# Scattering edge logits of a graph layer into two tables instead of one, with the order of splits, unpacking and softmax changed

### What does this kernel compute?

```
h    = maximum(layernorm(x), 0)
feat = [h[src], h[dst]]                                  # 8704 x 2048
e    = relu(feat @ W + b)       # W_hh: edges 0..255, W_oo: 256..1535, W_ho: 1536..8703
logit = e @ W_a + b_a
alpha = softmax of logit over the edges with the same dst
z    = segment_sum(alpha * h[src], dst)
out  = x + relu([h, z] @ W_n + b_n)                      # W_hn for nodes 0..127, W_on for the rest
```

### What was edited?

Five things change. (1) ho and oo get a second table each: even tiles are scattered into the one, odd tiles into the other, each with a semaphore of its own, and a scatter waits for the one two tiles before it. The two are joined by an elementwise maximum when they are loaded. For that the fifth slot of `gath` is no longer used by oo tiles. Five tables are filled beforehand, and four of these fills go behind weight chunks 4 and 5 in SP's queue. SP also loads the odd oo table. (2) GpSimd's turn is written as rows of tile n, scatter of tile n - 4, which is the same order; rows wait for the logit of the tile that had the slot. (3) In VectorE's program the splits of chunks 24 to 33 stand ahead of the tiles of their step, unpacking of the parts 2 and 3 moves from between chunks 27 to 28 to between chunks 34 to 36, there are 10 one-hot buffers, and a batch stands ahead of a step's last tile. The hh logits are scattered at turn 54, and the hh table loaded at turn 55. (4) The oo part of the softmax is done block by block: join, row maximum, bias and exponential of a block of 128 rows; two blocks ahead of the products. (5) The lower part of G's last quarter moves between these blocks.

```diff
-HOTS = 8
+HOTS = 10
-TILES_OO = [2, 2, 3, 2, 2, 3, 2, 3]
-TILES_HH = [2, 2, 3, 2, 2, 3, 2, 3]
-TILES_TOP = [1, 1, 1, 2, 1, 1, 1, 2]
-TILES_G = [3, 2, 3, 2, 3, 2, 3]
-HOTS_HH = [4, 4, 4, 5, 4, 5, 0, 0]
+TILES_OO = [2, 2, 3, 2, 3, 2, 3, 2]
+TILES_HH = [2, 3, 2, 3, 2, 3, 2, 3]
+TILES_TOP = [1, 2, 0, 2, 1, 2, 0, 2]
+TILES_G = [3, 2, 3, 2, 3, 2, 2]
+HOTS_HH = [3, 4, 4, 4, 5, 4, 0, 0]
-OO_RUNS = (0, 2, 4, 6, 8)
-HH_AT = 46
+OO_RUNS = (0, 3, 6, 8)
+OO_SLOTS = (1, 2, 3, 0)
+LAG = 4
+HH_AT = 54
...
+SLOT_OF = [n % SLOTS if n < T_HO else OO_SLOTS[(n - T_HO) % 4] for n in range(T_NODE)]
+def done_before(n):
+    return max(m for m in range(n) if SLOT_OF[m] == SLOT_OF[n]) + 1
...
-    pair_tab = {k: dram(f"pairs_{k}", (N * N, 1)) for k in ("ho", "oo", "hh")}
+    pair_tab = {k: dram(f"pairs_{k}", (N * N, 1)) for k in ("ho", "oo", "hh", "ho_odd", "oo_odd")}
...
+            clear("ho")
             for c in range(RAW, CHUNKS):
                 sp.wait_ge(s_wused, c - RAW + 1)
                 sp.dma_start(raw[:, c % RAW], w_chunks[c]).then_inc(s_raw[c % RAW], 16)
+                if c < RAW + 2:
+                    for kind in (("ho_odd", "oo"), ("oo_odd", "hh"))[c - RAW]:
+                        clear(kind)
+            sp.wait_ge(s_scat[1], 16 * (T_NODE // 2))
+            sp.wait_ge(s_logit, T_NODE)
+            sp.dma_start(oo_odd, pair_tab["oo_odd"].rearrange("(b p n) o -> p b (n o)", p=P, n=N)).then_inc(s_tab_odd, 16)
...
+            for n, b in enumerate(ORDER):
+                act.wait_ge(s_peak, n + 2)
+                nc.scalar.activation(peak[:, 7, b:b + 1], peak[:, 6, b:b + 1], ACT.Exp).then_inc(s_exp, 1)
+                nc.scalar.activation(tab_sb[1][:, b], tab_sb[1][:, b], ACT.Exp, bias=peak[:, 5, b:b + 1]).then_inc(s_exp, 1)
...
             for j in range(8):
-                tiles(TILES_HH[j])
+                if j >= 6:
+                    split_lo(18 + j)
+                tiles(TILES_HH[j] - 1)
                 one_hots(HOTS_HH[j])
+                tiles(1)
...
-                tiles(TILES_TOP[j])
                 split_lo(26 + j)
-                if j == 1:
-                    unpack(2, 0, pair_steps, step_sums[:, 0], True)
-                if j == 2:
-                    unpack(3, 2, step_sums[:, 0], step_sums[:, 1], False)
+                tiles(TILES_TOP[j])
...
             for j in range(7):
                 tiles(TILES_G[j])
                 if j < 6:
                     split_lo(34 + j)
+                if j == 0:
+                    unpack(2, 0, pair_steps, step_sums[:, 0], True)
+                if j == 1:
+                    unpack(3, 2, step_sums[:, 0], step_sums[:, 1], False)
                 if j in (2, 5):
                     g_lo(j // 3)
...
                 if j == PEAK_HO:
-                    step(early_peak(0, pk_ho))
+                    dve.wait_ge(s_tab[0], 48)
+                    for a in range(2):
+                        i = nc.vector.tensor_tensor(tab_sb[0][:, 2 * a:2 * a + 2], tab_sb[0][:, 2 * a:2 * a + 2], ho_odd[a],
+                                                    ALU.max)
+                    step(i)
+                    step(table_peak(0, pk_ho))
...
+            def late_peak(b):
+                at = slice(b, b + 1)
+                step(nc.vector.tensor_tensor(tab_sb[1][:, b], tab_sb[1][:, b], oo_odd[:, b], ALU.max))
+                step(nc.vector.tensor_reduce(pk_ho[:, at], tab_sb[1][:, b], AX.X, ALU.max))
+                step(nc.vector.tensor_tensor(m[:, at], m1[:, at], pk_ho[:, at], ALU.max))
+                nc.vector.tensor_tensor(drop[:, at], m1[:, at], m[:, at], ALU.subtract)
+                step(nc.vector.tensor_scalar(pk_hh[:, at], m[:, at], ba[:, 0:1], None, ALU.add))
+                nc.vector.tensor_scalar(bias2[:, at], pk_hh[:, at], -1.0, ba[:, 0:1], ALU.mult, ALU.add).then_inc(s_peak, 1)
...
+            dve.wait_ge(s_tab_odd, 16)
+            late_peak(ORDER[0])
+            late_peak(ORDER[1])
-            g_lo(3)
...
+                if n < 2:
+                    late_peak(ORDER[n + 2])
+                if n == 1:
+                    g_lo(3)
                 if n:
                     lower_att(n - 1)
...
             def scatter(n):
-                kind, at = "ho" if n < T_HO else "oo", column(n)
+                kind, at = ("ho" if n < T_HO else "oo") + ("_odd" if n % 2 else ""), column(n)
+                pool.wait_ge(s_logit, n + 1)
+                if n >= 2:
+                    pool.wait_ge(s_scat[n % 2], 16 * (n // 2))
...
-            for n in range(SLOTS, T_NODE + SLOTS):
+            for n in range(LAG, T_NODE + LAG):
...
-                pool.wait_ge(s_logit, n - SLOTS + 1)
-                if n > SLOTS:
-                    pool.wait_ge(s_scat, 16 * (n - SLOTS))
-                scatter(n - SLOTS)
-                if n < T_NODE:
+                if SLOTS <= n < T_NODE:
+                    pool.wait_ge(s_logit, done_before(n))
                     p_rows(n)
                     q_rows(n)
+                scatter(n - LAG)
                 if n == HH_AT + 1:
                     pool.wait_ge(s_hhscat, 16 * T_HH)
                     pool.wait_ge(s_diff, 4)
                     load_table(2)
-                if n == T_HO + SLOTS:
-                    pool.wait_ge(s_scat, 16 * T_HO)
+                if n == T_HO + LAG + 2:
+                    for side in range(2):
+                        pool.wait_ge(s_scat[side], 16 * (T_HO // 2))
                     load_table(0)
+                    load_ho_odd()
```

More of the change, by code:

```diff
@@ L71, in column @@
     n -= T_HO
-    return T_HO + OO_RUNS[n % SLOTS] + n // SLOTS
+    return T_HO + OO_RUNS[n % 4] + n // 4
+SLOT_OF = [n % SLOTS if n < T_HO else OO_SLOTS[(n - T_HO) % 4] for n in range(T_NODE)]
+VISIT = [SLOT_OF[:n].count(SLOT_OF[n]) for n in range(T_NODE)]
+def done_before(n):
+    return max(m for m in range(n) if SLOT_OF[m] == SLOT_OF[n]) + 1
 def build(nc, x, src, dst, w_chunks, biases, w_a, b_a, out):
@@ L158, in build @@
         tab_sb = [stage[:, 0], gath[:, 0, 0:2, :].rearrange("p a (b n) -> p (a b) n", n=N), stage[:, 1]]
+        ho_odd = [gath[:, a, SLOTS - 1].rearrange("p (b n) -> p b n", n=N) for a in range(2)]
+        oo_odd = gath[:, 0, 2:4, :].rearrange("p a (b n) -> p (a b) n", n=N)
         att = gath[:, 1, 2:4, :].rearrange("p a (b n) -> p (a b) n", n=N)
@@ L216, in _, with clear @@
             sp.wait_ge(s_empty, 1)
-            for t in pair_tab.values():
-                sp.dma_start(t.rearrange("(p n) o -> p (n o)", p=P), stage[:, 0].rearrange("p b n -> p (b n)")
-                              ).then_inc(s_tabs, 16)
+            def clear(kind):
+                sp.dma_start(pair_tab[kind].rearrange("(p n) o -> p (n o)", p=P),
+                             stage[:, 0].rearrange("p b n -> p (b n)")).then_inc(s_tabs, 16)
+            clear("ho")
             for c in range(RAW, CHUNKS):
@@ L372, in g_hi, with exps @@
                 i.then_inc(s_ghi, 1)
-            def exps(kind, ready, bias_at, order=range(NB)):
+            def exps(kind, ready, bias_at):
                 act.wait_ge(s_peak, ready)
-                for b in order:
+                for b in range(NB):
                     nc.scalar.activation(tab_sb[kind][:, b], tab_sb[kind][:, b], ACT.Exp,
@@ L884, in load_table, with load_ho_odd @@
                                ).then_inc(s_tab[kind], 16)
+            def load_ho_odd():
+                table = pair_tab["ho_odd"].rearrange("(b p n) o -> p b (n o)", p=P, n=N)
+                for a in range(2):
+                    pool.dma_start(ho_odd[a], table[:, 2 * a:2 * a + 2]).then_inc(s_tab[0], 16)
             def p_rows(n):
-                kind, slot, at = "ho" if n < T_HO else "oo", n % SLOTS, column(n)
+                kind, slot, at = "ho" if n < T_HO else "oo", SLOT_OF[n], column(n)
                 nc.gpsimd.indirect_dma_start(edge_p[:, slot], None, node_tab[kind][0][:, :],
@@ L935, in _ @@
                     load_table(2)
-                if n == T_HO + SLOTS:
-                    pool.wait_ge(s_scat, 16 * T_HO)
+                if n == T_HO + LAG + 2:
+                    for side in range(2):
+                        pool.wait_ge(s_scat[side], 16 * (T_HO // 2))
                     load_table(0)
-            pool.wait_ge(s_scat, 16 * T_NODE)
+                    load_ho_odd()
+            for side in range(2):
+                pool.wait_ge(s_scat[side], 16 * (T_NODE // 2))
             load_table(1)
```

43 lines of the change are left out of this document (17 added, 26 removed).

### What does the profiler show before the change?

One profiled execution on the slowest core, in us unless ns is written; L12 is line 12 of the kernel. 1 busy time (PEld: TensorE's weight loads), 2 busy tenths in 40 slices (PEclk: granted clock), 3 DMA queues, 4 the chain that ended last, 5 costly groups with the idle time before them and its releaser, 6 DMA issues.

```text
span 526.3 us, 5077 instructions
## 1 busy us (share of the span) xinstructions
PE 441.6 (84%) x1779; PEld 328.2 (62%) x1784; DVE 352.5 (67%) x649; ACT 154.2 (29%) x216; POOL 256.5 (49%) x220
## 2 busy tenths in 40 slices
PE   2699999979999999989797919849999598195397
PEld 2588888868888885434243418638888486184285
DVE  5753043118986673556879969999866776894854
ACT  3911050156023101545274531312123302123300
POOL 2030000307566755567668767657676667745000
PEclk9899999999999999999899968969999979699599
DMA  8997244866768668757567567756766667412412
GB/s 334 374 417 278 81 169 148 305 257 205 259 225 281 199 192 305 249 166 248 162 200 254 150 222 213 301 184 222 267 211 224 216 204 240 129 44 80 160 61 100
DMA packets 38201, 112.32 MB, mean 213 GB/s; under 512 B 13302, under 2 KB 13302, under 8 KB 32672
## 3 DMA queue, kind: packets, MB, share of 16 engines
q0 software_dynamic: 22576, 46.91, 28.7%
q1 hardware_dynamic: 9888, 53.03, 26.7%
q10 hardware_dynamic: 5712, 12.06, 6.2%
HBM read 123.80 MB, written 15.76 MB: 265 GB/s over the span
## 4 chain that ended last, share of the span: by engine, by line
DMA 31%; PE 22%; issue 20%; DVE 13%; POOL 12%; ACT 2%; POOLq 0%; DVEq 0%; ACTq 0%
DMA pairs_ho<-logit,cell 22%; PE bank L710 6%; PE bank L712 6%; PE bank L711 6%; POOL gath L888 5%; DMA pairs_oo<-logit,cell 4%; POOL gath L895 4%; DVE g_raw L440 3%; POOL pairs_ho L901 3%; DMA gath<-q_ho,q_index 2%; DVE gath L495 2%; PE bank L854 1%; PE bank L856 1%; PE bank L855 1%; DMA gath<-pairs_oo 1%
## 5 line engine op out<-in xcount | busy, mean ns | idle before, releaser
L710 PE MATMUL bank<-w_hi,h_t 128*128 128x512 f32 x448 | 180.2, 402 | 42.8 <-DVE g_raw L440 20.8
L711 PE MATMUL bank<-g_raw,h_t 128*128 128x512 f32 x448 | 178.7, 399 | 0.0
L712 PE MATMUL bank<-w_hi,h_t 128*128 128x512 f32 x448 | 178.2, 398 | 0.0
L495 DVE TENSOR_TENSOR gath<-gath 128x512 f32<-128x512 f32 x132 | 85.3, 687 | 73.5 <-DMA gath<-q_ho,q_index 62.6
L710 PEld LDWEIGHTS bank<-w_hi,h_t 128*128 128x128 f32 x448 | 86.9, 194 | 63.7 <-issue 17.8
L257 ACT ACTIVATE w_hi<-raw 128x1024 fp32r<-128x1024 f32 x64 | 64.0, 1062 | 148.5 <-PE bank L712 88.1
L901 POOL DMA_INDIRECT pairs_ho<-logit,cell x56 | 73.0, 1303 | 65.2 <-DMA pairs_ho<-logit,cell 49.3
L440 DVE TENSOR_TENSOR g_raw<-raw,w_hi 128x512 fp32r<-128x512 f32 x128 | 80.2, 687 | 32.9 <-ACT w_hi L257 32.9
L888 POOL DMA_INDIRECT gath<-p_ho,i_src x56 | 61.9, 1106 | 78.8 <-DMA p_ho<-stage 60.8
L712 PEld LDWEIGHTS bank<-w_hi,h_t 128*128 128x128 f32 x448 | 86.9, 194 | 18.7
L711 PEld LDWEIGHTS bank<-g_raw,h_t 128*128 128x128 f32 x448 | 87.0, 194 | 18.2
(11 more groups left out here) (126 smaller groups left out, 256.9 us busy)
## 6 DMA issues: line engine op xcount, KB each, us to landing
raw<-w_chunks SPq DMA_DIRECT2D x40, 1024.0 KB
gath<-x SPq DMA_DIRECT2D x4, 512.0 KB, 4.9
h_dram<-h_sb SPq DMA_DIRECT2D x1, 2048.0 KB, 13.5
p_ho<-stage ACTq DMA_DIRECT2D x2, 1024.0 KB
q_ho<-stage ACTq DMA_DIRECT2D x2, 1024.0 KB
p_oo<-stage ACTq DMA_DIRECT2D x2, 1024.0 KB
q_oo<-stage ACTq DMA_DIRECT2D x2, 1024.0 KB
x_again<-x ACTq DMA_DIRECT2D x2, 1024.0 KB, 6.6
```

Of the source, the lines that this page charges most:

```text
L495: i = nc.vector.tensor_tensor(p[:, cols], p[:, cols], q[:, cols], ALU.add)
L710: nc.tensor.matmul(to, hi, w_high, start=first, stop=False)
L711: nc.tensor.matmul(to, hi, w_low, start=False, stop=False)
L712: return nc.tensor.matmul(to, lo, w_high, start=False, stop=last)
```

### How fast was the old version?

| | us |
|---|---|
| median of 3 executions (525.46 to 535.11) | 530.32 |
| profiled execution, its time | 528.09 |
| profiled execution, its span | 526.3 |
| busy: TensorE | 441.6 (84%) |
| busy: VectorE | 352.5 (67%) |
| busy: GpSimd | 256.5 (49%) |
| busy: ScalarE | 154.2 (29%) |

### Did it help?

Run time went down by 3.5%.

The changed kernel took 510.68 us (median of 4 executions, 506.92 to 512.88) beside 530.46 for the kernel before (4, 525.46 to 535.11): a ratio of 0.965, 95% interval 0.955 to 0.975. A second round gave 508.21 (6, 504.50 to 509.27) beside 527.5, 0.962 (0.957 to 0.967). The forecast was 509.5. The profiled execution took 509.84, its span 507.7.

A forecast was written before the change was run, and what follows sets the result against it. It took GpSimd's wait for each scatter's landing as the bound, 5.35 us a tile over a floor of 4.51. 290.1 + 143.1 + 11 + 61.4 = 505.6 us of span, plus 4.0: 509.5 predicted against 530.32, range 496 to 530.

The forecast's parts named there:

- The scatter's wait is the cause, and two tables end it: GpSimd's loop: the wait for the previous scatter all but vanishes, a tile takes 4.5 to 4.8 us, not 5.35.
- Rival (a): Two scatters in flight land twice as late, about 10.7 us; GpSimd keeps 5.35 us a tile, 537.7 us; 13%.
- Rival (b): Scatter waits vanish but move to gathered rows, 27.3 us of waiting stays after chunk 24's split; 531 us; 10%.
- H at 290.1: H, when VectorE starts splitting chunk 24: 299.74 less 9.6 us of TensorE's one-hot waits; the written order caps the gain.
- 143.1 us of work between H and L: VectorE's work from chunk 24's split (H) to the last logit (L): 140.6 us as before plus one 2.47 us tile.
- I = 11: I, VectorE's remaining waiting from chunk 24's split to the last logit: 11 us, between 0 and 27.3.
- The hh stall: VectorE at tile 56 waits for rows queued behind the hh table's load in GpSimd: 11.3 - 4.9 = 6 us.
- the ho tables' load: It stands ahead of tile 63's rows in GpSimd's queue; with three tiles and two splits as cover, 1 to 3 us.
- The jitter: Allowance in VectorE's waiting for the lower number of oo slots (four for five) and jitter: 3 us more.
- The tail of 61.4: Last logit to end of span: 61.4 us, 2.8 longer; peaks by block and TensorE's last quarter outweigh the faster drain.
- Clears costed at nothing: Five tables cleared, not three, delay VectorE's first evacuation to about 55; a cover of 5 us makes it free.
- Rival (c): The clears of the tables come late, adding 6 us to the sum: 515.5 us; 10%.

The follow-up runs named there:

- experiment 1: Changed kernel with each scatter again waiting for the one just before it, two tables and new order kept: 544.5 us, 1.039 of the kernel before.
- experiment 6: Changed kernel with eight one-hot buffers, not ten, and the list of batches that fits them: 508.88 us, 0.964 of the kernel before.
- experiment 2: Changed kernel with VectorE's order of before (eight one-hot buffers, tiles ahead of splits, early hh load), two tables kept: 503.35 us, 0.956; again 502.17 us, 0.951.
- experiment 7: Changed kernel with GpSimd's four sums at the end cut to one column of each block: 508.53 us, one execution, only its profile read.
- experiment 8: Changed kernel with VectorE's order of before and the oo maxima in one pass (the single pass), two tables kept: 499.19 us, 0.943 of the kernel before.
- experiment 9: Kernel of experiment 8 with the load of the two ho tables three turns later: 502.08 us, 0.951 of the kernel before.
- experiment 5: Changed kernel with the hh table's load two turns later and the ho tables' loads behind the last rows: 505.4 us, 0.954 of the kernel before.
- experiment 3: Changed kernel with the oo maxima of all blocks in one pass, G's last lower part right behind: 508.8 us, 0.966 of the kernel before.
- experiment 4: Changed kernel with four tiles moved from the upper products to ahead of the split of chunk 24: 505.95 us, 0.963 of the kernel before.

### Why was the prediction right?

The time was right to 1.2 us, and each step can be checked.

- *The scatter's wait is the cause, and two tables end it.* Right: 49.3 us became 0.9, and experiment 1, which brings the wait back alone, loses all of the gain. Rival (a) needed landings of about 10.7 us; those that the trace gives took 2.3 to 8.2. Rival (b), waits that move to the rows, is out too: 12.4 us remain, not 27.3.
- *H at 290.1, capped by the written order.* Right (291.32, and 290.12 in the second round), with the wait for one-hot rows gone and 9.9 us of idling forecast as some 10. Two reasons in it were idle, the extra buffers and the batch ahead of a tile: experiments 6 and 2 show that faster tiles do it without them. And one row was misread: the 0.31 us of the earlier trace rows is VectorE's idle time until ScalarE's half was done, not a lag behind it. So before the change both came to that point almost together, and VectorE had to get there earlier as well for H to fall; the forecast had asked for that.
- *143.1 us of work between H and L.* 140.5 busy and, with 12.4 of waiting taken from 154.65, 1.8 of small gaps: 142.3, with 32 tiles counted behind H.
- *I = 11.* The sum came out, 12.4, but by luck: none of its parts did. The hh stall was forecast at 6 and measured 4.1, at the forecast tile and for the forecast reason: from the load's issue to the rows' landing took 8.8 us (387.24 to 396.00) and not 11.3, since the q rows were there 5.5 us after their issue at 390.54, where 7.06 and 2 more for the megabyte ahead of them had been put in. The term that was mis-sized most is the ho tables' load, "three tiles and two splits as cover: 1 to 3 us": it cost 7.8. That cover would be some 12 us; when the load was issued, at 420.27, VectorE had only the split in hand and one tile, up to 423.64, 3.4 us. Behind the hh stall GpSimd ran gap to gap at its floor, and VectorE, at 2.5 us a tile, had eaten the lead. From 420.27 to the rows' landing at 431.33 (424.84 plus 6.49 on the chain) are 11.1 us; less the cover, 7.7. The jitter, 3 us, was 0.5. So some 5.8 us too few in one part stood against 1.9 and 2.5 too many in the other two.
- *The tail of 61.4.* 61.7, with its inner steps: the evacuation of G's last quarter at L + 16.8 (16.2 to 18.3 forecast), the last block at L + 33.1 (33.2). The contention from the Trainium skill's page "SBUF — State Buffer", section "Who interferes with whom", estimated at 2.5 us with 2.1 hidden, is there: 2.3 us by experiment 7, and without it VectorE waits 2.1 us for ScalarE in its place.
- *Clears costed at nothing.* They were not free where they stand: VectorE's first evacuation waited for them until 57.62, 13 us later than at 44.55, with 55 forecast. The cover held: the split of chunk 4 began at 61.72, ahead of TensorE's need for it, and H shows no delay. Rival (c) is out. Timeline of VectorE, kernel after:

```profile
57.62 2.48 DVE L509 TENSOR_TENSOR stage<-bank,bias 128x512 f32<-128x512 f32 x4 [19.39 <-DMA pairs_hh<-stage]
61.72 2.50 DVE L465 TENSOR_TENSOR g_raw<-raw,w_hi 128x512 fp32r<-128x512 f32 x4 [1.61 <-ACT w_hi L281]
```

What the prediction didn't ask is what the other four changes are worth. It named the price of some of them, but made no forecast without them; experiment 2 shows that without those to VectorE's order the kernel is 6 us faster. The caps that it named itself fit that: in the old order VectorE idles 4.07 us and not 9.9 at the split of chunk 24, one more tile is done by then, and the long stalls behind the loads of the hh and ho tables are gone. No run undoes the one without the other.

### What carries over to other kernels?

A wait for a DMA's landing is worth what it does to the loop's floor: compare the landing with one turn and with two, and a second buffer is sized before it is built. When the loop then runs at its issue floor, lead is what covers every load put into its queue: count the cover at the moment of the issue, in what the consumer still has in hand, not in the tiles of the written order. And try a change that comes with a reordering once without it: here the two tables with VectorE's order of before took off more than the whole change, some 25 us and, with the single pass, some 30, where the whole took some 20.

### What did the runs show of the hardware that was not expected?

**H follows the granted clock.** The same order of experiments 8 and 9 came to H at 294.77 and 288.44. Windows of both, first 8, then 9 (length, busy us and counts of TensorE, weight loads, VectorE, ScalarE, GpSimd, then the granted clock, DMA share and GB/s):

```profile
0.00:40.00 40.00, 24.86 (x104) 20.59 (x105) 25.09 (x74) 18.50 (x26) 7.15 (x13) 0.91 0.92 334
...
80.00:120.00 40.00, 37.11 (x174) 31.34 (x173) 7.72 (x15) 8.99 (x16) 4.69 (x5) 0.96 0.63 233
...
200.00:240.00 40.00, 37.31 (x114) 18.27 (x115) 21.44 (x44) 15.08 (x24) 26.15 (x25) 0.96 0.68 227
```

```profile
0.00:40.00 40.00, 26.45 (x116) 22.42 (x117) 25.08 (x74) 18.63 (x26) 7.62 (x13) 1.00 0.90 331
...
80.00:120.00 40.00, 37.11 (x181) 31.06 (x180) 10.07 (x26) 12.51 (x20) 6.37 (x7) 1.00 0.59 212
...
200.00:240.00 40.00, 37.57 (x116) 17.17 (x117) 25.82 (x55) 17.82 (x29) 31.46 (x29) 1.00 0.78 257
```

In the windows left out the granted clock was 1.00 in both. Worked out from the three, 0.09, 0.04 and 0.04 of 40 us are 6.8 us, an estimate of what the lower clock cost experiment 8 if TensorE set the pace there; H lay 6.3 us apart. Over the first 288 us the mean granted clock was 1.00 where H came at 287.6 to 288.4 (experiments 5, 6 and 9), 0.99 at 290.1 to 292.2 (both rounds of the changed kernel, experiment 2 twice, experiment 7) and 0.98 at 293.4 to 294.8 (experiments 3, 4 and 8). It was 0.99 for the kernel before as well. By the same estimate the lower clock cost that kernel 3.4 us up to 285 us and the kernel after 1.6, so at most some 2 of the 8.4 us that H gained are the clock's. A mean below 1.00 is time at the lower of the clock's two levels, 1.2 and not 2.4 GHz. So up to 7 us of a profiled span went with the clock here and not with the edit: TensorE's program up to H is the same in 8 and 9. Why the clock was granted differently was not tried.

**The contention goes by who began first, and costs a short instruction as much as a long one.** Beside GpSimd's sums, VectorE's two-input operations on one to four columns took up to 1.26 us and not 0.16, and GpSimd's four sums 5.83 where they had taken 4.95 alone. An instruction with almost no work of its own lost as much as one of 512 columns (L701 1.05 us, L698 0.79). Timelines of VectorE and GpSimd, first experiment 8 and then experiment 3:

```profile
454.86 6.92 POOL L991 TENSOR_TENSOR stage<-stage 128x512 f32<-128x512 f32 x4 [5.89 <-DVE stage L691]
456.12 4.53 DVE L697 TENSOR_TENSOR gath<-gath 128x1024 f32<-128x1024 f32 x2 [1.35 <-DMA gath<-pairs_oo]
```

```profile
460.65 2.35 DVE L698 TENSOR_TENSOR gath<-gath 128x1024 f32<-128x1024 f32 x2
460.82 7.00 POOL L992 TENSOR_TENSOR stage<-stage 128x512 f32<-128x512 f32 x4 [8.26 <-DVE stage L692]
```

In experiment 8 the sums were running when the two joins of 128x1024 began, and the two sides took turns: the joins took 2.33 and 2.28 us, the last two sums 2.24 each where the first two had taken 1.29 and 1.26. In experiment 3 the joins began 0.17 us ahead of the sums. They took 2.35 together, as long as the two over the ho tables with nothing beside them (2.36, L680 at 445.89 in the kernel after), and the first sum took 3.34, the other three 1.26 each.
